# The four corners of a gathered block summed by one reduction in place of two additions

### What is the reference?

```python
corners = [(y0, x0, (y0 + 1 - py) * (x0 + 1 - px)), (y0, x0 + 1, (y0 + 1 - py) * (px - x0)),
           (y0 + 1, x0, (py - y0) * (x0 + 1 - px)), (y0 + 1, x0 + 1, (py - y0) * (px - x0))]
for yi, xi, wgt in corners:
    ...
    g = jax.vmap(lambda xb, l: xb[:, l])(xf, lin)
    out = out + g.reshape(B, C, K, H, W) * (wgt * valid)[:, None]
```

### Which lines change?

Both additions of a block (the two upper corners plus the two lower ones, in place, then left plus right) become one reduction over the four corners, which reads the weighed block with the corner as its innermost axis. The in-place write of the half sum is gone. With only one step left, block 1's sum now lies wholly in the first tile of the next part, and block 3's in the first tile of the second slot.

```diff
-            def add_rows(g, j):
-                tile = gathered_tile(g, j)
-                return chain.add(v.tensor_tensor(tile[:, :, 0:2 * C], tile[:, :, 0:2 * C], tile[:, :, 2 * C:], ALU.add))
-
-            def add_columns(n, g, j):
+            def add_corners(n, g, j):
                 part, tile = n * PARTS + g, gathered_tile(g, j)
                 if not known_zero(n) or g >= 2:
                     dve.wait_ge(turned, (part - 1) * CHUNKS)
-                v.tensor_tensor(values[:, g % 2, j], tile[:, :, 0:C], tile[:, :, C:2 * C], ALU.add
+                v.tensor_reduce(values[:, g % 2, j], tile.rearrange("p k (m c) -> p k c m", c=C), AX.X, ALU.add
                                 ).then_inc(weighted, 1)
...
                     if q == 0:
                         if s > 0:
                             chain.upto(summed[0])
-                        add_columns(n, g, 1)
+                        add_corners(n, g, 1)
                         summed[0] = weigh_corners(n, g, 2)
                     if q == 1:
                         chain.upto(summed[0])
-                        chain.upto(add_rows(g, 2))
-                        add_columns(n, g, 2)
+                        add_corners(n, g, 2)
                     if q == 2:
                         summed[0] = weigh_corners(n, g, 3)
                 if e == 1 and live(n):
                     if q == 0:
                         chain.upto(summed[0])
-                        summed[0] = add_rows(g, 3)
-                    if q == 1:
-                        chain.upto(summed[0])
-                        add_columns(n, g, 3)
+                        add_corners(n, g, 3)
                 if e == 2 and live(m):
...
                     if q == 1:
                         chain.upto(summed[0])
-                        chain.upto(add_rows(h, 0))
-                        add_columns(m, h, 0)
+                        add_corners(m, h, 0)
                     if q == 2:
-                        chain.upto(weigh_corners(m, h, 1))
-                        summed[0] = add_rows(h, 1)
+                        summed[0] = weigh_corners(m, h, 1)
```

### Where does the old version spend its time?

One profiled execution on the slowest core, in us unless ns is written; L12 is line 12 of the kernel. 1 busy time (PEld: TensorE's weight loads), 2 busy tenths in 40 slices (PEclk: granted clock), 3 DMA queues, 4 the chain that ended last, 5 costly groups with the idle time before them and its releaser, 6 DMA issues.

```text
span 6437.7 us, 74261 instructions
## 1 busy us (share of the span) xinstructions
PE 4748.6 (74%) x24997; PEld 2179.5 (34%) x24997; DVE 2918.8 (45%) x5468; ACT 1810.3 (28%) x1991; POOL 3173.5 (49%) x3094
## 2 busy tenths in 40 slices
PE   1776867787777777868677777787778678677774
PEld 1333323333333333334333333333333333333331
DVE  4434445444443454445444444454445344444343
ACT  1222323232232332323222222332233223232321
POOL 3545455545455545455545555445445545545540
PEclk7887888888888888888888888888888888888887
DMA  4354555555555565555645555465555645556552
GB/s 117 126 162 148 167 155 166 165 159 165 168 166 153 161 184 162 160 163 172 167 148 170 163 169 161 156 181 165 159 161 164 171 147 169 166 158 170 164 164 72
DMA packets 479567, 1024.29 MB, mean 159 GB/s; under 512 B 261924, under 2 KB 298116, under 8 KB 474628
## 3 DMA queue, kind: packets, MB, share of 16 engines
q1 hardware_dynamic: 325636, 516.15, 28.0%
q10 hardware_dynamic: 55296, 302.01, 13.7%
q0 software_dynamic: 98304, 201.52, 12.2%
HBM read 864.66 MB, written 73.99 MB: 146 GB/s over the span
## 4 chain that ended last, share of the span: by engine, by line
PE 57%; another core or an unknown queue 19%; issue 13%; DVE 7%; DMA 1%; SPq 1%; ACT 1%; ACTq 0%; POOL 0%; DVEq 0%; POOLq 0%
PE ps_r L1454 41%; PE ps_y L1466 4%; PE ps_c L1440 4%; PE ps_t L1480 2%; DVE col_hat L1166 2%; PE ps_a L1393 2%; PE ps_a L1440 2%; DVE ring L1177 1%; PE ps_y L1487 1%; DVE ring L1181 1%; PE ps_c L1526 1%; SPq L414 0%; PE ps_c L1506 0%; ACT select L650 0%
## 5 line engine op out<-in xcount | busy, mean ns | idle before, releaser
L600 POOL DMA_INDIRECT ring<-patch_table,idx_part x3072 | 3165.3, 1030 | 3081.2 <-issue 1256.7
L1454 PE MATMUL ps_r<-select,image 128*128 128x512 f32 x6912 | 3514.6, 653 | 677.9 <-DVE col_hat L1166 413.9
L1166 DVE TENSOR_TENSOR col_hat<-ps_r,col_hat 128x512 f32<-128x512 f32 x1152 | 793.8, 689 | 3260.9 <-remote 1867.0
L1454 PEld LDWEIGHTS ps_r<-select,image 128*128 128x128 f32 x6912 | 1362.3, 207 | 2302.5 <-issue 1858.3
L650 ACT ACTIVATE select<-row_in,minus_row 128x1536 f32<-128x1536 f32 x384 | 605.3, 1576 | 1206.2 <-remote 527.7
L652 ACT ACTIVATE select<-select,one_col 128x1536 f32<-128x1536 f32 x384 | 605.2, 1576 | 12.5
L669 ACT COPY samples<-ps_t 128x512 f32<-128x512 f32 x256 | 149.6, 584 | 1487.2 <-remote 1013.9
L1466 PE MATMUL ps_y<-col_hat,w_dense 128*32 128x128 f32 x9216 | 384.1, 283 | 185.2 <-issue 136.3
L1177 DVE TENSOR_TENSOR ring<-ring,w_cur 128x768 f32<-128x768 f32 x512 | 486.6, 950 | 14.1 <-DMA ring<-patch_table,idx_part 14.1
L1466 PEld LDWEIGHTS ps_y<-col_hat,w_dense 128*32 128x32 f32 x9216 | 243.6, 111 | 539.4 <-issue 480.9
L1480 PE MATMUL ps_t<-ident,values 128*128 128x128 f32 x1024 | 180.3, 301 | 245.1 <-issue 157.6
(11 more groups left out here) (230 smaller groups left out, 2449.4 us busy)
## 6 DMA issues: line engine op xcount, KB each, us to landing
row_in<-coord_table ACTq DMA_DIRECT2D x384, 768.0 KB
col_hat<-coord_table SPq DMA_DIRECT2D x384, 768.0 KB
ring<-patch_table,idx_part POOLq DMA_INDIRECT x3072
taps_c<-plane_act SPq DMA_DIRECT2D x144, 268.1 KB
taps_c<-xn_c SPq DMA_DIRECT2D x192, 130.0 KB
coord_table<-wino SPq DMA_DIRECT2D x64, 216.0 KB
wino<-xn_a SPq DMA_DIRECT2D x96, 130.0 KB
plane_act<-act_c SPq DMA_DIRECT2D x192, 65.0 KB
```

What stands on the lines that cost most here:

```text
L600: nc.gpsimd.indirect_dma_start(out=ring[j][:, h % 2, k, :], out_offset=None, in_=table, in_offset=bass.IndirectOffsetOnAxis(ap=idx_part[:, ...
L1166: v.tensor_tensor(hat_t, ps_r[:, (s + t) % 2], hat_t, ALU.mult).then_inc(tile_weighed, 1)
L1454: ins = mm(ps_r[:, (s + t) % 2], image[:, m, t], select[s % 2][:, m], start=(m == 0), stop=(m == PAIRS - 1))
```

### What were the times without the change?

| | |
|---|---|
| median of three runs | 6436.69 us (6424.28 to 6442.65) |
| profiled execution, its own time | 6439.53 us |
| span of that profile | 6437.7 us |
| TensorE matmul busy | 4748.6 us, 74% |
| VectorE busy | 2918.8 us, 45% |
| ScalarE busy | 1810.3 us, 28% |
| GpSimd busy | 3173.5 us, 49% |
| moved by DMA | 1024.29 MB, mean 159 GB/s |
| granted TensorE clock, mean | 0.846 |

### Did it help?

The edit cost 8.0% of the run time.

The changed kernel takes 6950.12 us (median of ten runs, 6892.51 to 7002.94) against 6428.66 us before (ten runs, 6401.24 to 6464.69): 8.0% slower, ratio 1.0802 with a 95% interval of 1.0758 to 1.0847. The ratio leaves out one run of the changed kernel (7002.94 us), a slow one, over 1.5% above the fastest. The profiled execution took 6915.79 us with a span of 6914.0 us; the mean granted clock of TensorE was 0.824 (before 0.846).

What follows compares the result with a forecast made beforehand. The chain of waits was put at TensorE 57%, loads and other unseen queues 19%, VectorE 7%. VectorE's 3 us and two small, opposite order effects gave 6435 us, no change, range 6395 to 6480 us.

Steps and rivals of the forecast that it cites:

- the large remote wait: Before VectorE's fold product, once in each tile: 1867 of 3261 us idle was for something remote, taken as the hat loads.
- The order: Places of block 1's and block 3's sums: two shifts, both called small and of opposite sign.
- block 1's whole sum now in one tile with the multiply of block 2: First tile of the next part: 0.6 us more before block 2's multiply, pushing fold products back by half a microsecond.
- block 3's buffer free one tile earlier: Block 3 done one tile earlier: gathers can start earlier, sharing DMA engines with the loads; small, no figure.
- The price of the reduction: In each of 512 gathered blocks: about 950 ns, perhaps 850 ns, replacing additions of 552 and 354 ns.
- the rival: Reduction across a 32-element stride takes 1.3 us: 180 us more VectorE work, a fifth shows, 6475 us; chance of slower 0.27.
- VectorE's time: VectorE's total work stays within about 40 us of before; at 7% of the chain, 3 us of the end.

### Why was the prediction wrong?

The forecast was no change, 6435 us with a range up to 6480 us. The measured 6950 us lie far outside it.

**The main cause.** The change summed block 3 of each part in one step, one tile earlier than its second addition had been, and so freed that block's gather buffer one tile earlier. GpSimd then issued the 24 gathers of a part without the pause after 18 of them, and during such a run TensorE's results reach VectorE late, so the tiles stand still. With nothing changed in the new kernel but the message that frees this buffer, held back by one tile, the kernel took 6564 us in place of 6950 us: 386 of the 521 us. In a part where one tile was followed through the traces, VectorE's wait for it was 16.2 us before, 23.0 us with the change and 14.6 us with the message held back, and six gathers take 6 x 1.25 = 7.5 us. Over the whole profile, the time in which VectorE was free and the tile's matmuls had ended by the profile, and yet the tile did not go on (waits over 2 us), was 1832 us before, 2249 us with the change and 1826 us with the message held back.

**What bounds the kernel.** The prediction read the large remote wait ahead of VectorE's fold product (its multiply of TensorE's result by the column hats, 1867 us of waiting) as late loads of the hats. The runs speak against it. By the kernel's text only the first of three fold products waits for a load, and 155 of the 200 tiles that stood for over 2 us in the kernel before were not the first. Without the gathers, and with all the hat loads, there is no remote wait left and the changed kernel takes 4550 us. Some 2400 us of the changed kernel's time are bound to the gathers, and the profile's "remote" was their mark. That 29% of the span (1867 of 6438 us) lay there should have led to the question who was active in those gaps. In 10 us of one such gap of the changed kernel TensorE, VectorE and ScalarE did nothing, and only GpSimd, at 1.25 us a gather, and the DMA engines, at a share of 0.39, were at work.

**The order.** This is the step that failed most. The prediction named the right two moves (block 1's whole sum now in one tile with the multiply of block 2, and block 3's buffer free one tile earlier) and called both small and of opposite sign. If the first was a loss, the second was to be a help, as it lets gathers start earlier; the prediction put no figure on it. Those earlier gathers cost 386 us. With two additions kept and only their places changed, the kernel lost 1.9% (6591 us). With the reduction kept and block 3's put back alone by one tile, it took 6512 us, 438 us less. With block 1's moved back alone it took 6828 us, some 120 us less. The early release is the larger of the two by far.

**The price of the reduction.** It was put at 950 ns, with 1.3 us as the rival, and measured 1487 ns. The rate of 1.03 ns an element was taken from passes that read at least 32 neighbouring elements in a row, and the reduction steps over 32 elements each time. Reading neighbours, the same instruction took 943 ns, close to the estimate of 950 ns. The Trainium skill has a rule that bears on this, in "SBUF — State Buffer", section "Door 1: The DMA port swizzle": an access that moves to another 16-byte line pays a penalty, and it names a step of four fp32 elements as the furthest that is free. The runs agree with it in direction, 943 ns at step 1 and 1487 ns at step 32; no run here tried a step of four or eight. By the Trainium skill's page "VectorE: DVE Perf Modes", section "The perf-mode tier table (the rule you actually need)", a reduction runs at the basic rate only, as an fp32 operation on two tensors does. The 943 ns agree with that, since the multiply over 768 elements took 950 ns. The mis-sized price by itself is not the main miss: with the reduction at 943 ns and in the new order the kernel still took 6689 us.

**VectorE's time.** The prediction took VectorE's work to stay within about 40 us and let 7% of that reach the end, 3 us. With 310 us of additional passes at the old places the kernel took 6453 us against 6438 us, no difference, so there this part held. With the reduction of 1485 ns and block 3 in its old tile it took 6512 us, 1.2% or some 85 us more than before, and without gathers the changed kernel was 102 us slower than the old one. So with the release where it was, or with nothing to release, about a third of the 298 us of added work shows. The runs don't part what of it is the length of the reduction and what is block 1's place.

**What stays open.** First, by what way a run of gathers holds TensorE. A quarter of the bytes changed nothing, the DMA engines were busy to only 0.18 and 0.39 in the standing stretch that was followed, and for the first 12 us of that run TensorE and GpSimd had worked side by side, so it is neither bandwidth nor an immediate exclusion. In that stretch TensorE's message for a tile whose matmuls end at 3362.0 us in the profile is recorded at 3383.71 us. Since those ends are modelled, it isn't shown whether the message alone was late or the last of the work too. Second, why the length of the reduction costs so much more once the buffer is freed early: in the new order the pass of 943 ns gave 6689 us and that of 1487 ns 6950 us, while at the old places half a microsecond more per block gave nothing. 176 of these 261 us are again standing time (2073 and 2249 us), with about as many gathers in unbroken runs (2868 and 2748), so the length of the runs is not all that counts. Third, with the message held back 135 of the 521 us stayed, and with block 3's reduction moved back 85 us; the runs don't part these further.

### What carries over to other kernels?

When a step that also frees a buffer is shortened or moved, work out what the producer behind the buffer will do with it earlier: a wait that looks like a loss may be the pause in which another engine gets on. Where a profile has a large wait with no named releaser, look at which engine is the only one active in those gaps, and take that engine's work out once; here the kernel took 2400 us less. And read from the kernel's text whether the waiting instruction waits for a load at all. And price a pass by rows with the same step between elements, not only by the same number of elements.

### What did the runs show of the hardware?

- A VectorE reduction of 128 x 768 fp32 elements took 943 ns with neighbouring elements and 1487 ns with a step of 32 elements.
- In long runs of gathers by GpSimd (1.25 us from one to the next) the results of TensorE stopped coming, and came again 3.8 to 5.0 us after the start of the last gather, in the part that was followed. A message of TensorE was recorded 21.7 us after the end that the profile gives its matmuls. Tiles stood like this for 1832 us before and 2249 us after the change, and for 7 and 2 us without gathers. The mean granted clock was 0.824 with the gathers in the changed kernel and 0.971 without; in the standing stretch shown it fell from 1.00 (2.4 GHz) to 0.50 (1.2 GHz) after TensorE had gone idle, so the lower level there came behind the standstill.
- 3072 gathers account for some 2000 us of the kernel before (6436 us with, 4448 us without), with 201.5 MB or 12.2% of the DMA engines' time, and a quarter of the bytes gave the changed kernel back nothing that can be measured (6928 us).
